# Diagonal 32x32 blocks of a triangular inverse kept side by side on narrow tiles, in an eight-core transformer kernel

### What is the reference?

```python
def step(S, inp):                      # one token, per head; S is 128 x 128
    qt, kt, vt, gt, bt = inp
    S = S * jnp.exp(gt)[..., :, None]
    u = (vt - jnp.einsum('bhk,bhkv->bhv', kt, S)) * bt[..., None]
    S = S + kt[..., None] * u[..., None, :]
    ot = jnp.einsum('bhk,bhkv->bhv', qt, S)
    return (S, ot)
...
q = short_conv(hidden_states @ Wq, conv_q_w)
k = short_conv(hidden_states @ Wk, conv_k_w)
v = short_conv(hidden_states @ Wv, conv_v_w)
g = -jnp.exp(A_log) * jax.nn.softplus(g + dt_bias.reshape(1, 1, H, D))
beta = jax.nn.sigmoid(hidden_states @ Wb)
q = l2norm(q.reshape(B, T, H, D)) * D ** (-0.5)
k = l2norm(k.reshape(B, T, H, D))
o = kda_scan(q, k, v, g, beta)
o = rmsnorm(o, o_norm_w) * jax.nn.sigmoid(go)
```

### What was edited?

The diagonal 32x32 blocks of a chunk, four of them, are stored side by side by partition: `NBc`, `Tc`, `Xc` and `Wc` hold 32 (or 16) columns a chunk instead of 128. Levels 0 to 4 work on these, with one VectorE or ScalarE instruction for all eight chunks instead of two or four. Their matmuls are cut to one for each 32x32 block, four a chunk where there were two a chunk. Level 5 uses blocks of 32 and level 6 a block of 64, copied without a mask. Full-size `Xf` and `Bf` are put together at the end: GpSimd copies the diagonal blocks into them (`diagonals`, ten small copies a step), ScalarE and VectorE write the blocks off the diagonal. The product of the diagonal (`front_diagonal`) is cut to 32x32 blocks too.

Lines left out are marked by "..."; the removed lines of the cut functions are those of the listing above.

```diff
@@ -27,7 +27,8 @@
 GW = G * T
 CHUNKS = GW // P
 LEVELS = 7
-FLIPPED = 5
+INNER = 5
+BLK = 32
 LAYERS = 4
 EXPAND = 8
...
-        Xi = take(GW).rearrange("p (c t) -> p c t", c=CHUNKS)
-        Wi = take(GW).rearrange("p (c t) -> p c t", c=CHUNKS)
+        def chunks_of(n):
+            return take(CHUNKS * n).rearrange("p (c t) -> p c t", c=CHUNKS)
+        NBc = take(2 * CHUNKS * BLK).rearrange("p (c k t) -> p c k t", c=CHUNKS, k=2)
+        Tc, Xc, Wc = chunks_of(BLK), chunks_of(BLK), chunks_of(BLK // 2)
+        A5, W5 = chunks_of(BLK), chunks_of(BLK)
+        A6, W6, T64 = chunks_of(64), chunks_of(64), chunks_of(64)
+        Xf, Bf = chunks_of(P), chunks_of(P)
         U = take(GW).rearrange("p (c d) -> p c d", c=CHUNKS)
         S0 = take(GW // 2).rearrange("p (b d) -> p b d", b=G)
...
-        w_ps, t_ps = ([bank[2 + hf][:, 256 * i:256 * i + 256] for hf in range(2)] for i in range(2))
+        lev_ps = [bank[0][:, 256 * i:256 * i + 256] for i in range(2)]
+        w_ps, t_ps = bank[1][:, 0:128], bank[1][:, 128:256]
+        l5_ps, w5_ps, x5_ps = bank[2], bank[1][:, 256:512], bank[3][:, 0:256]
+        l6_ps, w6_ps, x6_ps = (bank[0], bank[2]), bank[1], bank[3]
         tok = [slice(HALF * h, HALF * h + HALF) for h in range(2)]
@@ -428,7 +443,7 @@
             def back_level(s, l):
                 m = 1 << l
-                pool.wait_ge(lev_done, 14 * s + 2 * l + 2)
+                pool.wait_ge(lev_done, LEVELS * s + l + 1)
                 if l > 0:
                     pool.wait_ge(dt_done, 6 * s + l)
...
                 if l < LEVELS - 1:
                     nc.gpsimd.tensor_tensor(D[l + 1], dm[:, :, 0], dm[:, :, 1], ALU.mult).then_inc(dt_done, 1)
+            def on_diagonal(s, part, dst, src, rows, signal):
+                for n, r in enumerate(rows):
+                    q = slice(BLK * r, BLK * r + BLK)
+                    pool.wait_ge(quad_done, 10 * s + part + n)
+                    nc.gpsimd.tensor_copy(dst[q, :, q], src[q, :, :]).then_inc(quad_done, 1)
+                pool.wait_ge(quad_done, 10 * s + part + len(rows))
+                pool.nop().then_inc(signal, 1)
+            def diagonals(s):
+                pool.wait_ge(n_reset, 4)
+                pool.wait_ge(ks_done, 7 * s + 6)
+                pool.wait_ge(dt_done, 6 * s + 6)
+                pool.wait_ge(gate_done, s + 1)
+                if s > 0:
+                    pool.wait_ge(ot_done, s)
+                if s < STEPS - 1:
+                    pool.wait_ge(ab_done, s + 2)
+                pool.wait_ge(t_ev, INNER * s + INNER)
+                if s > 0:
+                    pool.wait_ge(w_done, 6 * s)
+                on_diagonal(s, 0, T64, Tc, range(2), td_done)
+                pool.wait_ge(x_ev, INNER * s + INNER)
+                if s > 0:
+                    pool.wait_ge(u_done, 2 * s)
+                on_diagonal(s, 2, Xf, Xc, (2, 3, 0, 1), xd_done)
+                if s > 0:
+                    pool.wait_ge(o_done, s)
+                on_diagonal(s, 6, Bf, NBc[:, :, 1, :], range(4), bd_done)
             def back_reset(s):
-                pool.wait_ge(w_done, 12 * s + 12)
-                nc.gpsimd.memset(NB[:, :, 0, :], 0.0).then_inc(n_reset, 1)
-                pool.wait_ge(u_done, 2 * s + 2)
-                nc.gpsimd.tensor_copy(Xi[:, :, :], ident_all).then_inc(x_reset, 1)
...
+                    if l == 5:
+                        diagonals(s - 1)
                 if s < STEPS:
@@ -640,22 +687,43 @@
                 last.then_inc(a_done, 1)
             def back_level(s, l):
+                m = 1 << l
                 if l == 0:
                     return
...
+                if l == 5:
+                    act.wait_ge(nb_done, LEVELS * s + l + 1)
+                    act.wait_ge(n_reset, 4)
+                    if s > 0:
+                        act.wait_ge(o_done, s)
+                    src = l5_ps.rearrange("p (c k m) -> p c k m", c=CHUNKS, k=2)
+                    for r in (0, 64):
+                        last = nc.scalar.activation(Bf[r:r + 32, :, r + 32:r + 64], src[r:r + 32, :, 1, :], ACT.Copy)
+                    last.then_inc(b_ev, 1)
+                act.wait_ge(w_done, 6 * s + l)
+                if l < INNER:
+                    dst, src = Wc, w_ps.rearrange("p (c n) -> p c n", c=CHUNKS)
+                elif l == 5:
+                    dst, src = W5, w5_ps.rearrange("p (c n) -> p c n", c=CHUNKS)
+                else:
+                    dst, src = W6[64:128], w6_ps[64:128, :].rearrange("p (c n) -> p c n", c=CHUNKS)
+                nc.scalar.activation(dst, src, ACT.Copy).then_inc(w_ev, 1)
+                if l == 6:
+                    act.wait_ge(nb_done, LEVELS * s + l + 1)
+                    for i in range(2):
+                        src = l6_ps[i][0:64, :].rearrange("p (c k m) -> p c k m", c=4, k=2)
+                        last = nc.scalar.activation(Bf[0:64, 4 * i:4 * i + 4, 64:128], src[:, :, 1, :], ACT.Copy)
+                    last.then_inc(b_ev, 1)
+            def cross_inverse(s):
+                act.wait_ge(xm_done, 2 * s + 1)
+                if s > 0:
+                    act.wait_ge(u_done, 2 * s)
+                src = x5_ps.rearrange("p (c n) -> p c n", c=CHUNKS)
+                for r in (64, 0):
+                    last = nc.scalar.activation(Xf[r:r + 32, :, r + 32:r + 64], src[r:r + 32, :, :], ACT.Copy)
+                last.then_inc(x5_ev, 1)
             def back_end(s):
@@ -697,6 +765,8 @@
                 if s > 1:
                     finish_norm(s - 2)
                 for l in range(LEVELS):
+                    if l == LEVELS - 1:
+                        cross_inverse(s - 1)
                     if s < STEPS:
@@ -985,30 +1055,37 @@
             def front_diagonal(s):
                 dve.wait_ge(diag_done, s + 1)
                 if s == 0:
-                    dve.wait_ge(n_reset, 2)
-                mask = ident[:, :].bitcast(I32).unsqueeze(1).broadcast_to([P, 4, P])
-                for half in range(2):
-                    nc.vector.copy_predicated(NB[:, 4 * half:4 * half + 4, 1, :], mask,
-                                              pairs[0][:, 512 * half:512 * half + 512].rearrange("p (c t) -> p c t", c=4)
-                                              ).then_inc(diag_ev, 1)
+                    dve.wait_ge(n_reset, 1)
+                else:
+                    dve.wait_ge(bd_done, s)
+                mask = ident_b[:, :].bitcast(I32).unsqueeze(1).broadcast_to([P, CHUNKS, BLK])
+                nc.vector.copy_predicated(NBc[:, :, 1, :], mask, pairs[0][:, 0:256].rearrange("p (c t) -> p c t", c=CHUNKS)
...
+                                          ).then_inc(diag_ev, 1)
             def back_level(s, l):
                 m = 1 << l
-                nblk = 64 // m
-                for g in range(2):
-                    dve.wait_ge(lev_done, 14 * s + 2 * l + g + 1)
-                    if l == 0 and g == 0:
-                        dve.wait_ge(n_reset, s + 2)
-                        dve.wait_ge(diag_ev, 2 * s + 2)
-                    if l == 1:
-                        dve.wait_ge(x_ev, 14 * s + 2)
-                    if l > 1:
-                        dve.wait_ge(w_done, 12 * s + 2 * l - 3 + g)
-                    dst = NB[:, 4 * g:4 * g + 4, :, :].rearrange("p c k (b two m) -> p (c k) b two m", two=2, m=m)[:, :, :, 1, :]
-                    mask = mask_n[:, l, :].rearrange("p (b m) -> p b m", m=m).unsqueeze(1).broadcast_to([P, 8, nblk, m])
-                    nc.vector.copy_predicated(dst, mask, bank[g].rearrange("p (ck b m) -> p ck b m", ck=8, m=m)
+                dve.wait_ge(lev_done, LEVELS * s + l + 1)
+                if l == 0:
+                    dve.wait_ge(diag_ev, s + 1)
+                if 1 < l <= INNER:
+                    dve.wait_ge(w_done, 6 * s + l - 1)
+                if l < INNER:
+                    dst = NBc[:, :, :, :].rearrange("p c k (b two m) -> p (c k) b two m", two=2, m=m)[:, :, :, 1, :]
+                    mask = mask_n[:, l, :].rearrange("p (b m) -> p b m", m=m).unsqueeze(1).broadcast_to(
+                        [P, 2 * CHUNKS, 16 // m, m])
+                    nc.vector.copy_predicated(dst, mask, lev_ps[l % 2].rearrange("p (ck b m) -> p ck b m", ck=2 * CHUNKS, m=m)
                                               ).then_inc(nb_done, 1)
+                elif l == 5:
+                    if s > 0:
+                        dve.wait_ge(w_done, 6 * s)
+                    nc.vector.tensor_copy(A5[:, :, :], l5_ps.rearrange("p (c k m) -> p c k m", c=CHUNKS, k=2)[:, :, 0, :]
+                                          ).then_inc(nb_done, 1)
+                else:
+                    for i in range(2):
+                        src = l6_ps[i][0:64, :].rearrange("p (c k m) -> p c k m", c=4, k=2)
+                        last = nc.vector.tensor_copy(A6[0:64, 4 * i:4 * i + 4, :], src[:, :, 0, :])
+                    last.then_inc(nb_done, 1)
                 if l > 0:
@@ -1021,49 +1098,41 @@
```

(160 more changed lines are left out.)

103 lines of the change are left out of this document (23 added, 80 removed).

### What does the profiler show before the change?

The page is one execution under the profiler, slowest core; times in us unless marked ns, Lnnn a source line. Parts: engine busy times, 40 slices in busy tenths (PEclk is TensorE's granted clock), DMA queues, the critical chain, the costliest instruction groups (busy, mean ns, idle before and its releaser), DMA issues.

```text
span 508.6 us, 9192 instructions; the slowest of 8 cores (500.5 to 508.6 us)
## 1 busy us (share of the span) xinstructions
PE 393.2 (77%) x3832; PEld 338.4 (67%) x3832; DVE 310.2 (61%) x560; ACT 217.2 (43%) x422; POOL 109.9 (22%) x106
## 2 busy tenths in 40 slices
PE   3644977967788978886899876896668977789867
PEld 3544876744566867674877665685667856678757
DVE  0796143484999838999737999648876132321421
ACT  2230124597356453653533763532110348531530
POOL 0491001201333104242104242105161100000100
PEclk9985787995799899788899898999577989999969
DMA  7970000393000003400002000005300000000000
GB/s 207 309 264 1 1 1 1 104 350 126 1 2 1 3 2 101 149 1 1 3 1 84 1 2 1 2 1 161 130 3 1 1 0 1 0 1 0 2 0 10
DMA packets 6120, 25.86 MB, mean 51 GB/s; under 512 B 1968, under 2 KB 2752, under 8 KB 4544
## 3 DMA queue, kind: packets, MB, share of 16 engines
q1 hardware_dynamic: 6080, 25.28, 14.9%
HBM read 25.13 MB, written 0.15 MB: 50 GB/s over the span
## 4 chain that ended last, share of the span: by engine, by line
PE 42%; DVE 38%; ACT 12%; issue 4%; DMA 3%; SPq 1%; DVEq 0%
DVE arena L938 7%; DVE arena L1021 7%; DVE arena L1010 6%; PE psB L1214 6%; PE psA L1620 5%; DVE arena L1034 4%; DMA arena<-path_w_dram 3%; PE psB L1447 2%; DVE arena L1057 2%; PE psA L1413 2%; PE psB L1607 2%; PE psA L1236 2%; PE psA L1349 2%; PE psA L1396 2%; DVE arena L821 2%
## 5 line engine op out<-in xcount | busy, mean ns | idle before, releaser
L1447 PE MATMUL psB<-arena 128*64 128x32 f32 x1408 | 60.5, 241 | 32.3 <-DVE arena L1057 28.5
L1447 PEld LDWEIGHTS psB<-arena 128*64 128x64 f32 x1408 | 56.0, 161 | 41.4 <-issue 40.6
L441 POOL TENSOR_TENSOR arena<-arena 128x512 f32<-128x512 f32 (+1 forms) x28 | 31.3, 1117 | 140.1 <-PE psB L1439 116.0
L1010 DVE COPY_PREDICATED arena<-mask_n,psB 128x512 f32<-128x512 int32 x56 | 47.1, 893 | 13.4 <-PE psB L1434 7.9
L656 ACT ACTIVATE arena<-psB 64x128 f32<-64x128 f32 x80 | 21.9, 274 | 69.8 <-PE psB L1447 69.2
L1336 PE MATMUL psA<-hT,slots 128*128 128x256 f32 x160 | 44.2, 438 | 7.7 <-DVE arena L1076 5.1
L938 DVE SCALAR_TENSOR_TENSOR arena<-psA,par,arena 128x255 f32<-128x255 f32 (+2 forms) x120 | 47.6, 468 | 0.2 <-ACT arena L564 0.2
L1021 DVE TENSOR_TENSOR arena<-arena 128x512 f32<-128x512 f32 (+1 forms) x56 | 44.1, 828 | 0.0
L1336 PEld LDWEIGHTS psA<-hT,slots 128*128 128x128 f32 x160 | 34.7, 222 | 14.1 <-DVE arena L1076 5.3
L1439 PE MATMUL psB<-arena 128*64 128x64 f32 x768 | 34.3, 255 | 6.1 <-DVE arena L1021 3.6
L1439 PEld LDWEIGHTS psB<-arena 128*64 128x64 f32 x768 | 31.4, 167 | 9.0 <-DVE arena L1021 5.8
(11 more groups left out here) (209 smaller groups left out, 774.9 us busy)
## 6 DMA issues: line engine op xcount, KB each, us to landing
slots<-head_w_dram SPq DMA_DIRECT2D x4, 2048.0 KB, 13.7
arena<-ent_wT_dram SPq DMA_DIRECT2D x2, 1024.0 KB, 14.5
arena<-ent_pw_dram SPq DMA_DIRECT2D x2, 1024.0 KB, 16.6
arena<-beta_rows SPq DMA_DIRECT2D x4, 512.0 KB, 5.5
wo_slot<-wo_dram SPq DMA_DIRECT2D x4, 512.0 KB, 5.7
slots<-w_gu_dram SPq DMA_DIRECT2D x1, 2048.0 KB, 11.3
w_at<-w_at_dram SPq DMA_DIRECT2D x1, 1280.0 KB, 14.8
arena<-path_w_dram SPq DMA_DIRECT2D x1, 1024.0 KB, 14.4
```

Of the source, the lines that this page charges most:

```text
L441: nc.gpsimd.tensor_tensor(ks, ks, dsel.broadcast_to(list(ks.shape)), ALU.mult).then_inc(ks_done, 1)
L1010: nc.vector.copy_predicated(dst, mask, bank[g].rearrange("p (ck b m) -> p ck b m", ck=8, m=m)).then_inc(nb_done, 1)
L1447: last = mm(dst[64 * h:64 * h + 64, 64 * (c % 4) + 32 * h:64 * (c % 4) + 32 * h + 32], weights[:, 64 * h:64 * h + 64], cols[:, b, :], star ...
```

### How fast was the old version?

| what | value |
|---|---|
| time, median of 2 runs | 510.11 us (509.98 to 510.25) |
| profiled execution, own time | 510.41 us |
| span of its slowest core | 508.6 us (all cores 500.5 to 508.6) |
| TensorE busy, matmuls | 393.2 us (77%), 3832 records |
| VectorE busy | 310.2 us (61%), 560 instructions |
| ScalarE busy | 217.2 us (43%) |
| GpSimd busy | 109.9 us (22%) |
| chain that ended last | PE 42%, DVE 38%, ACT 12%, issue 4% |

### What happened to the run time?

The changed kernel takes 488.81 us (median of 11 runs) against 510.22 us (median of 10) for the kernel before on the same chips, or 21 us less.

What follows compares the result with a forecast made beforehand. VectorE was taken to end the waits up to level 4, with TensorE pacing levels 1 to 5 after the change. Three front steps of about 6 us (18) plus 11 in the last gave 29 off 510.1: 481 us, range 462 to 504.

Steps and rivals of the forecast that it cites:

- VectorE's saving, 17.5 us a step: Level copies, transposes and masked copies of each head-group step: VectorE's 24.1 us fall to 6.6, saving 17.5 us a step.
- That only a part of it would count, because TensorE caps the rest: Levels 1 to 5: TensorE sets the pace at little under today's 44 us; about 4 us of saving lie in level 0.
- What the levels would give, 7 us in each of three steps and 11 in the last: Front steps: 4 us from level 0, 1 from the diagonal, 2 from the levels; last step: 11 us.
- the forecast of 1.5 us a level: Last step, without projections: 1.5 us saved in each of five levels, besides 4 us from level 0.
- That the tail of a step, the chain behind level 5, hardly changes: Behind level 5 a serial chain of ScalarE and TensorE sets the end and hardly changes; 0.8 us for ScalarE's new copies.
- A record of TensorE at 18 to 30 ns: Groups of 64 records on four column groups: 1.2 to 1.9 us each, adding 0 to 10 us a step to TensorE.
- Slower to 525 us by TensorE's groups: Records keep 35 ns, groups take 2.2 us, TensorE gains 14 us a step: near 525 us; slower by over 2%, 0.11.

### Why was the prediction right in its direction and too large in its sum?

The prediction was 481 us, 462 to 504; 488.8 us were measured. It forecast 29 us less and 21 came.

**The main cause.** The kernel became faster because VectorE, which had filled the levels of every step (33.6 of 34 us), got copies and transposes on half the elements in half as many instructions: its busy time fell from 310.2 to 245.9 us. With this work put back alone (304.1 us busy) the changed kernel took 535 us, 4.2% above the kernel before, instead of 489. With TensorE's groups of levels 1 to 4 made as long as before (1.11 us each, TensorE busy 392.6 us in all for 393.2 before) and VectorE's saving kept, it still took 490.5 us, a ratio to before of 0.9555 against 0.9551. So VectorE's saving is the cause, and TensorE's shorter groups brought nothing net.

**VectorE's saving, 17.5 us a step: right.** 16.1 us a step were measured. The price of the copies was a little low (0.45 us said, 0.55 measured), that of the transposes too (0.36 said, 0.45 measured), and VectorE's scaling of keys and queries, which the change leaves alone, went from 828 to 947 ns an instruction, 6.7 us in all. The Trainium skill, "VectorE: DVE Perf Modes", section on the TRN2 errata, says that an instruction pays a fixed latency on top of its elements; this trace agrees, with 446 ns for half of what took 708.

**That only a part of it would count, because TensorE caps the rest: right.** 64 us of work gave 21 us of time. Taking still more of VectorE's copies away (8 us of busy time) left the ratio at 0.9647, no better than 0.9551. Leaving out half of TensorE's narrow matmuls at levels 1 to 4 did shorten the levels, from 150 to 158 us over the four steps to 141 to 142, and the kernel to 482.1 us.

**What the levels would give, 7 us in each of three steps and 11 in the last: right in sum.** From VectorE's copy of the diagonal to TensorE's first group of level 6 the four steps of core 5 took 187.7 us before and 154.7 after, 33 us less. The three steps with projections gave 25.2 us of it, the last 7.8. In the last step level 0 gave 2.9 us where 4 were forecast, and the five levels behind it 4.9 where 7.5 were: the forecast of 1.5 us a level had no gaps in it, and gaps of 0.6, 1.3, 1.7 and 0.9 us stood in four groups of that step. TensorE ran much of it at 1.2 GHz, as before the change: 64 records took 1.05 us for 0.72 (the granted clock of the stretch was 0.67 on core 2, and 0.75 in the kernel before on core 5).

**That the tail of a step, the chain behind level 5, hardly changes: wrong, and the step that cost the forecast its 8 us.** Only 0.8 us a step were taken for ScalarE's new copies. From level 6 to the next copy of the diagonal the steps of core 5 took 98.1 us before and 110.0 after: 12 us went back here, 9.6 of them in the three steps with projections. This is 9.5 us more than ScalarE's copies were taken for, and so all of the 8 us that are missing from the forecast. It stands on all eight cores (97 to 98 us before, 108 to 114 after) and in the profile of every changed version of the kernel that was run (108 to 118), also where TensorE's groups of levels 1 to 4 had no gaps.

In the second step the loss is 2.5 us and can be followed. ScalarE's new copies of the inverse stand ahead of its norm, and they wait for TensorE:

```profile
234.80 0.76 ACT L725 ACTIVATE arena<-psB 32x256 f32<-32x256 f32 x2 [0.69 <-PE psB L1556]
```

The copies cost the 0.8 us that were forecast; the wait for them, 0.7 us, was not in the sum. TensorE then waits 3.3 us for ScalarE where it waited 1.4, and the same four records behind the wait run slower. Before and after, core 5:

```profile
253.59 1.98 PE L1349 MATMUL psA<-arena,ones 128*128 128x512 f32 x4 [1.36 <-ACT arena L576]
```
```profile
238.04 3.63 PE L1418 MATMUL psA<-arena,ones 128*128 128x512 f32 x4 [3.29 <-ACT arena L623]
```

The granted clock of the four records was 1.00 before and 0.52 after. So it is in each of the three steps on each of the eight cores: 1.98 us before, 2.6 to 3.8 after. For the whole tail of this step the granted clock went from 1.00 to 0.88. The mean granted clock of the cores fell from 0.87 to 0.89 down to 0.82 to 0.84.

**A record of TensorE at 18 to 30 ns: wrong, and the reasoning stopped too early.** With four column groups 64 records took 0.72 us, 11 ns each, so a group became shorter than before (1.13 us) and not longer. The prediction had the right sign of the overlap between column groups and too little of it. The Trainium skill, "TensorEngine Tiling (Array Packing)", section on instruction overhead, puts about 60 cycles on each matmul. The trace comes near that where neighbours lie on other column groups: 32 matmuls of two records each in 0.72 us are 22.5 ns a matmul, 54 cycles at 2.4 GHz. On two column groups a matmul took three times that (16 in 1.13 us, 71 ns).

**What ate TensorE's shorter groups: not in the prediction.** Rows of narrow records stop in the middle for 0.4 to 2.5 us, with no semaphore waited for: 17.7 us in two of the groups of the slowest core, where the kernel before had none. With half as many matmuls again (96 records a group for 64) the gaps grew to 29 us and the kernel to 517.6 us at least; with 32 wider records in the same 1.0 to 1.1 us a group these gaps went and the kernel was back at 490.5. So 64 short records with gaps and 32 longer ones without cost the same. The gaps don't explain why less came than was forecast: with groups of 1.11 us and no gaps in them, which is better than the 1.2 to 1.9 us of the forecast, the kernel was no faster.

In the trace every one of these stops, 82 on the eight cores, ends 1.2 to 1.6 us after a transfer of 16 KB on the queue that brings TensorE its instructions, and 2.2 to 2.9 us after that transfer began; in the run with 96 records a group all 155 end 1.2 to 1.6 us after one. Such a transfer comes once in some 256 records, that is 128 matmul records and their weight loads. By an estimate from these numbers they last 1.4 us at 11 ns a record, less than the 2.2 us from the start of a transfer to TensorE's going on, and 4.5 us at 35 ns, which is more. So the times say that TensorE waits for its instructions there; no run changed the transfers alone. The Trainium skill, "Runtime: NRT & Kernel Launch", section on instruction fetch mechanics, has the instructions streamed in blocks of 16 KiB and the cost of crossing a block mostly hidden. The blocks are those of the profile (44 of 0.72 MB together, against 30 of 0.49 MB before); that their cost is mostly hidden does not hold for these rows.

**Slower to 525 us by TensorE's groups: did not come.** The groups were shorter, not longer. But the number was near what 96 records a group gave.

What stays open: with VectorE's work put back the changed kernel is 21 us slower than the kernel before, which had about the same VectorE time. The tails behind level 6 were 9 to 13 us longer than before on six cores and 18 on two, and the levels 10 to 14 us longer. In the levels the gaps, the lower clock, the loss of two halves that overlapped, and the waits that the repeats added were not taken apart. No run puts the old tail back alone, so of its 12 us only what the times of the second step show is known. ScalarE's copies of `W` also became fewer (21.9 us in 80 before, 8.4 in 24 after), and no run has that alone.

### What carries over to other kernels?

Where one engine is busy 99% of a stretch, cutting its work pays until the next engine's order or wait takes over; read that engine's share in the same stretch before the forecast (here TensorE's 27 of 34 us, and a third of the saved work came through). Follow the change past the stretch that it is made for: here the levels gave 33 us and the tails behind them took 12 back; in the step that was followed, new copies with a wait of their own stood ahead of work that TensorE needed. Many narrow matmuls on separate column groups are cheap by the record, but count the records that stand in a row as well: 192 of them, with as many weight loads, ran into gaps that ate what they had saved, where 96 hardly did. And moving an engine's instructions to break such a row gains nothing where another wait stands right behind the gap (with half a projection put into two rows of each step: 488.6 us, as without).

### What did the runs show of the hardware that was not expected?

- 32x32 matmuls on four column groups leave the engine at 11 ns a record (64 in 0.72 us), weight load included; 64-column ones on two groups at 35 ns (32 in 1.11 us), whether they stream 16, 32 or 64 columns.
- Rows of such records stop for 0.4 to 2.5 us, and every stop ends 1.2 to 1.6 us after a 16 KB transfer of instructions (82 of 82). With half as many records in a row at most one such stop a core was left, of 0.5 to 1.9 us at level 0 of the last step.
- The same four 512-column records took 1.98 us after an idle time of 1.4 us, at a granted clock of 1.00, and 3.63 us after one of 3.3 us, at 0.52. What stood ahead of the idle time also changed, to narrower records, and no run has the longer wait alone.
